# Four small shifts of work in a fused decoder layer: longer FFN passes at a branch, six key tiles ahead, one more turn copied by ScalarE, one more head squared by VectorE

## The chip, the cores and the metric

The kernel runs on one core of one Trainium2 chip, in float32. The metric is the device time of one execution in microseconds, the median of several runs.

## The reference, cut to what matters

One decoder layer over x of shape (4, 1024, 256), with four batches. Each line below is computed for each batch.

```
x = x + Attn(LN(x))       # 16 heads of width 16, weights of attention exp(-arccosh(1 + 2|q-k|^2 / ((1-|q|^2)(1-|k|^2))))
x = x + Cross(LN(x), ctx) # 16 heads of width 64, 77 keys of the context, softmax
x = x + FFN(LN(x))        # one of 8 experts, chosen per batch from the mean of LN(x); 256 -> 1024 -> 256 with relu
```

With u = cosh argument, exp(-arccosh(u)) = u - sqrt(u^2 - 1). The kernel gets the u part of all keys from one small matrix (`Gm`) and has to compute sqrt(z^2 - 1), with z >= 1, for each pair of query and key.

## The kernel before, in words

**Attention in quads.** The 1024 x 1024 scores of 16 heads are cut into 64 quads per batch (q = 0 to 63): four heads, 128 keys, 512 queries. TensorE writes the four heads' scores of a quad into four PSUM banks (`scores`, L1301). Each head then needs z = max(s, 0) + 1 and z squared. ScalarE squares the first head straight from PSUM (`square`, L532); in every fourth quad (q % 4 == 3, `second_by_scalar`) it takes the second head in the same instruction, in the other quads VectorE does the second head in two instructions, L889 (z, from PSUM) and L896 (z times z, in SBUF). VectorE also makes z of heads three and four (L891), and GpSimd squares these in SBUF (L416). ScalarE takes the root of all four heads (`take_root`, L540), two quads late. TensorE then adds root times v into bank 6 (`weigh`, L1316). TensorE may start the scores of quad q + 1 only when banks 0 and 1 of quad q have been read: it waits for `squared` of quad q and, where VectorE did the second head, for `z_second`.

VectorE's order inside a quad is: L889, L891, L896, then one step of the normalisation of the sums of eight quads (`acc_out` when q % 8 is 3, `recip` at 4, `share`, L784, at 7, `back`, L793, at 8), then `beside`. `share` reads two tiles in SBUF.

**What runs beside the quads.** In batches 1 to 3 the FFN of the batch before is cut into parts of TensorE, which `beside` puts behind the scores of chosen quads: 32 hidden slots (`hidden_beside`, L1242) and then 32 output parts (`y_beside`, L1269). Hidden slots 0 to 3 stand at quad 0. Each slot is one 128 x 128 x 512 product, issued as four matmuls of 32 output rows each. Each float32 matmul shows as two records, with two weight loads. The second layer norm's first tiles are normalised by GpSimd in quads 49 to 52 (L408), transposed by TensorE at quads 53 and 55 (`TURN_AT`, L1158), and ScalarE copies them out (`xT_out`, L487).

**The jump.** Whether the norms allow the quick path is known only at run time, from a flag. TensorE reads the flag after the second of the four `Gm` products (L1224), runs `scores(0)` and `beside(0)`, and then meets `pe.If(fast == 0)`: in the quick path it branches over the whole general path. Before the hidden slots of quad 0 it waits for `g_ready` (L744).

**The front of the next batch.** At the end of a batch, q and k of the next one are turned into the layout of `kq` in 16 turns (`front_turns`, L1209): four transposes into one of four banks, then a copy. Even turns are copied by ScalarE (L513), odd ones by VectorE (L733). Turn n waits for the copy of turn n - 4.

**The exchange (cross attention).** Eight query tiles t. For each: scores against the folded keys into banks 0 to 3 (`x_scores`, L1388), on VectorE the maximum (L952) and the shift (L957), on ScalarE exp (L605), on VectorE the sum, its reciprocal and the product (L964, L966, L968), ten transposes (`x_turn`, L1411), three copies by ScalarE (`p_out`, L599), ten key tiles of `x_weigh` (L1425), two records each. The scores of tile t + 1 wait for the shift of tile t. At t = 6 the sums of tile 5, the sixth exchange, take key tiles 0 to 3 ahead of the scores of tile 7, and tiles 4 to 9 follow those scores. The sums of tile 6 use bank 3 and wait for the shift of tile 7.

No planner decides the order; each engine's queue is written out by hand, and semaphores tie them.

Of the kernel before, what the change touches and what calls it, by code (L numbers as in the profile page):

```python
# [19 lines left out]
def decoder_layer(nc, x, ctx_in, wq, wk, wv, wo, Wq, Wk, Wv, Wo, bo, Wr, br, W1, b1, W2, b2, out):  # L20
# [7 lines left out]
    E, _, FF = W1.shape  # L28
    T = N // P
    CT = C // P  # L30
    G = H // 4
# [7 lines left out]
    PT = -(-NKEY // P)  # L39
# [8 lines left out]
    with ctx:  # L48
# [132 lines left out]
        def x_piece(t, i):  # L181
            return PS[:, (4, 5, 7 if t else 4)[i], :]

        def x_place(t):
            return PS[:, 3 if t == T - 2 else 6, 0:C]

# [4 lines left out]
        TURN_AT = (53, 55)  # L191
        NORM_AT = 49

        def hidden_slots(q):
            return ((0, 1, 2, 3), (4, 5), (6,), (7,))[q] if q < 4 else (q + 3, q + 4) if q < 28 and q % 2 else ()

        def hidden_place(f):
            return PS[:, 6 if f == 1 else 7, :]
# [20 lines left out]
            return 2 + 2 * (q % 2)  # L219

        def second_by_scalar(q):
            return q % 4 == 3

        def by_vector(q):
            return sum(not second_by_scalar(i) for i in range(q))
# [3 lines left out]
            x_in=16, presets=2, f_stats=1, f_std=1, f_xhat=T, f_tr=TH, f_xt=TH,  # L229
            qk=TH, v=T, squares=TH, qk_out=TH, norm=TH, shrink=TH, scales=TH, v_out=T,  # L230
            nlow=1, nlowT=1, flag=1, scaled=2,
            turned=4 * G, turn_s=2 * G, turn_v=2 * G, gmat=G, g_ready=G,
            scored=QUADS, squared=QUADS, z_second=by_vector(QUADS), z_pair=QUADS, z_sq_pair=QUADS,
            z_sq_second=by_vector(QUADS), rooted=QUADS, pv=QUADS,
            acc_out=HALVES, inverse=HALVES, shared=HALVES, o_ready=2 * GP - 1 + 4,
# [19 lines left out]
        def after(eng, name, n, b):  # L255
            assert 0 < n <= PER[name]
            eng.wait_ge(sem[name], PER[name] * b + n)
# [16 lines left out]
        TURNS = [(w, g, half) for half in range(2) for w in (1, 0) for g in range(G)]  # L274

        def turn_place(n):
            return PS[:, (6, 7, 2, 3)[n % 4], :]

        def after_turned(eng, n, b):
            after(eng, "turn_s", (n + 1) // 2, b)  # L280
            if n >= 2:
                after(eng, "turn_v", n // 2, b)

        def pair_banks(p):
            return PS[:, 2 + 2 * (p % 2):4 + 2 * (p % 2), :]
# [156 lines left out]
        def _(act):  # L442
# [8 lines left out]
            for i in range(2 * HP):  # L451
# [4 lines left out]
            turned = ([(WqT[:, 2 * i:2 * i + 2, :], 4 + i) for i in range(4)]  # L456
                      + [(wqkvT[:, :, i * C:(i + 1) * C], i) for i in range(3)]
                      + [(woT[:, :, :], 3)])
# [49 lines left out]
                                   ACT.Copy).then_inc(sem["v_out"], 1)  # L508

            def front_turned(b):  # L510
                for n, (w, g, half) in list(enumerate(TURNS))[0::2]:
                    after(act, "turned", n + 1, b)
                    act.activation((qT, kT)[w][:, g, half * 512:(half + 1) * 512], turn_place(n), ACT.Copy  # L513
                                   ).then_inc(sem["turn_s"], 1)
# [146 lines left out]
        def _(dve):  # L661
# [66 lines left out]
                                  norms[:, :, 1, :, :].rearrange("p t g j -> p t (g j)"), -1.0, 1.0, ALU.mult, ALU.add)  # L728

            def front_turned(b, half):  # L730
                for n, (w, g, _) in list(enumerate(TURNS))[half * 2 * G + 1:(half + 1) * 2 * G:2]:
                    after(dve, "turned", n + 1, b)
                    dve.tensor_copy((qT, kT)[w][:, g, half * 512:(half + 1) * 512], turn_place(n)  # L733
                                    ).then_inc(sem["turn_v"], 1)
# [339 lines left out]
        def _(pe):  # L1074
# [9 lines left out]
            for i in range(2 * HP):  # L1084
# [8 lines left out]
                w, hp = (Wk_sb, Wv_sb)[i // HP], i % HP  # L1093
# [141 lines left out]
            def hidden_part(b, s, bank, groups=1):  # L1235
                f, c = s // 2, s % 2
                ft, half = f // 2, f % 2
                if half == 0 and c == 0 and ft in (0, W1_FIRST):
                    after(pe, "w1_in" if ft else "w1_first_in", 16, b)
                n = P // groups  # L1240
                for j in range(groups):
                    mm = pe.matmul(bank[j * n:(j + 1) * n, :], W1_sb[:, c, ft * P + j * n:ft * P + (j + 1) * n],  # L1242
                                   xT[:, c, half * 512:(half + 1) * 512], start=(c == 0), stop=(c == CT - 1),
                                   skip_group_check=groups > 1)
                if c == CT - 1:
                    mm.then_inc(sem["h_prod"], 1)

            def hidden_beside(b, s):
                if s % 2 == 0:
                    f = s // 2  # L1250
                    if f == 0:
                        after(pe, "b1_out", 1, b)
                    elif f == 2:
                        after(pe, "h_act", 1, b)
                        after(pe, "h_dve", 1, b)
                    elif f > 2:
                        after(pe, "h_act" if f % 2 else "h_dve", (f + 1) // 2, b)
                hidden_part(b, s, hidden_place(s // 2), 4)

            def hidden_done(b):  # L1260
                after(pe, "w2_in", PER["w2_in"], b)
# [21 lines left out]
            def batch(b):  # L1283
# [99 lines left out]
                def x_scores(t, chunks=range(4)):  # L1383
                    if t >= 1:
                        after(pe, "shifted", t, b)
                    for i in chunks:
                        for c in range(CT):
                            last = pe.matmul(PS[:, i, 0:4 * NK], xT[:, c, t * P:(t + 1) * P],  # L1388
                                             Mb[:, c, 4 * i * NK:4 * (i + 1) * NK],
                                             start=(c == 0), stop=(c == CT - 1))  # L1390
                    if i == 3:
                        last.then_inc(sem["xsc"], 1)
# [22 lines left out]
                def x_weigh(t, keys=range(PT)):  # L1415
                    for k in keys:
                        n = P if k < PT - 1 else LAST
                        if k % 4 == 0:
                            after(pe, "pt_out", 3 * t + k // 4 + 1, b)
                        if k == 0:  # L1420
                            if t == T - 2:
                                after(pe, "shifted", T, b)
                            else:
                                after(pe, "x_res", min(t, T - 2), b) if t else after(pe, "o_res", 3, b)
                        last = pe.matmul(x_place(t), pT[0:n, t % 2, k, :], Nb[0:n, k, :],  # L1425
                                         start=(k == 0), stop=(k == PT - 1))
                    if k == PT - 1:
                        last.then_inc(sem["xo"], 1)
# [62 lines left out]
                for t in range(3, T):  # L1491
                    if t == TH:
                        after(pe, "xt", TH, b)
                    x_scores(t, range(3))
                    if t < T - 1:
                        x_turn(t - 1, range(1))
                    x_scores(t, range(3, 4))
                    if t == T - 1:
                        x_weigh(t - 2, range(4, PT))
                    x_turn(t - 1, range(3) if t == T - 1 else range(1, 3))  # L1500
                    x_weigh(t - 1, range(4) if t == T - 2 else range(PT))
                after(pe, "shifted", T, b)
                x_turn(T - 1)
                if b + 1 < B:
# [32 lines left out]
            for b in range(B):  # L1537
                batch(b)
# [44 lines left out]
```

## Time and profile before

| | us |
|---|---|
| median of 3 runs | 1398.29 (1398.21 to 1398.56) |
| the profiled execution | 1400.48 |
| its span | 1398.6 |
| mean granted clock of TensorE, share of full | 0.991 |
| PE busy | 1345.8 |
| DVE busy | 1029.0 |
| ACT busy | 864.0 |
| POOL busy | 617.8 |

PE is TensorE's matmuls, PEld its weight loads, DVE VectorE, ACT ScalarE, POOL GpSimd, SP the engine that issues the transfers. A row of the timeline gives the start and the duration in us, the engine, the source line, the operation with its shapes and the count of merged instructions. A bracket gives the idle time of the engine before it and what ended that idle time; "issue" is idle time for which the profile shows no wait.

### The profile page before, as it was taken

The numbers are of one execution on the slowest core, as the hardware profiler recorded it, in microseconds if no ns is written. First come the engines' busy times: TensorE is split into PE (matmuls) and PEld (weight loads), VectorE is DVE, ScalarE is ACT, GpSimd is POOL, SyncE is SP. The second block draws the span as 40 slices with busy tenths as digits, with TensorE's granted clock in tenths as the row PEclk, the third lists the DMA queues.
The fourth block names the chain that finished last, engine by engine and source line by source line (L and its number), as shares of the span: only waits on it lengthen the run. The fifth ranks groups of instructions, "written<-read, shape, count | busy, mean of one in ns | idle before, by whom it ended". The sixth has DMA issues, their size and how long they took to land.

```text
span 1398.6 us, 23927 instructions
## 1 busy us (share of the span) xinstructions
PE 1345.8 (96%) x9744; PEld 682.8 (49%) x9744; DVE 1029.0 (74%) x1576; ACT 864.0 (62%) x900; POOL 617.8 (44%) x334
## 2 busy tenths in 40 slices
PE   7999999899999999999999999999999999999979
PEld 5672222487732233377652233368772233358737
DVE  1568999778758888777867878877868788967721
ACT  4539998633458888832448888842438888853310
POOL 1118898400148778600128867810107876930010
PEclk9999999999999999999999999999999999999989
DMA  6830000000300000010030000010040000000010
GB/s 172 270 124 1 2 1 1 2 0 1 128 12 1 2 1 16 2 46 1 6 133 1 1 2 16 2 47 0 1 138 2 1 1 16 1 17 1 1 64 30
DMA packets 38554, 44.24 MB, mean 32 GB/s; under 512 B 5633, under 2 KB 35545, under 8 KB 38425
## 3 DMA queue, kind: packets, MB, share of 16 engines
q1 hardware_dynamic: 38425, 42.48, 9.3%
q8 instruction: 86, 1.41, 0.4%
q14 instruction: 43, 0.35, 0.1%
HBM read 28.18 MB, written 14.29 MB: 30 GB/s over the span
## 4 chain that ended last, share of the span: by engine, by line
PE 84%; ACT 5%; issue 5%; DVE 4%; POOL 2%; DMA 0%; ACTq 0%; SPq 0%; DVEq 0%
PE PS L1301 16%; PE PS L1316 13%; PE PS L1388 10%; PE PS L1425 10%; PE PS L1269 8%; PE PS L1242 8%; PE PS L1180 4%; PE PS L1411 2%; PE PS L1312 2%; ACT arena_t L532 2%; PE PS L1329 2%; PE PS L1224 2%; ACT arena_t L540 2%; PE PS L1209 1%; PE PS L1095 1%
## 5 line engine op out<-in xcount | busy, mean ns | idle before, releaser
L416 POOL TENSOR_TENSOR arena_t<-arena_t 128x1024 f32<-128x1024 f32 x256 | 556.3, 2177 | 306.1 <-DVE arena_t L891 303.5
L540 ACT ACTIVATE arena_t<-arena_t 128x2048 f32<-128x2048 f32 x256 | 487.9, 1909 | 1.3 <-POOL arena_t L416 0.6
L891 DVE TENSOR_SCALAR arena_t<-PS 128x1024 f32<-128x1024 f32 x256 | 311.0, 1215 | 18.7 <-PE PS L1301 18.6
L1301 PE MATMUL PS<-kq 18*128 18x512 f32 x2048 | 292.6, 640 | 22.5 <-ACT arena_t L532 12.6
L532 ACT ACTIVATE arena_t<-PS 128x512 f32<-128x512 f32 (+1 forms) x256 | 181.0, 707 | 133.7 <-PE PS L1301 129.6
L1316 PE MATMUL PS<-arena_t,v_aug 128*32 128x512 f32 x2048 | 253.5, 599 | 2.8 <-ACT arena_t L540 2.8
L889 DVE TENSOR_SCALAR arena_t<-PS 128x512 f32<-128x512 f32 x192 | 131.8, 686 | 95.6 <-PE PS L1301 94.3
L1301 PEld LDWEIGHTS PS<-kq 18*128 18x128 f32 x2048 | 80.7, 183 | 210.6 <-issue 117.5
L392 POOL MEMSET arena_a<- 128x3328 f32 (+1 forms) x8 | 14.7, 1834 | 306.1 <-PE PS L1425 253.3
L1425 PE MATMUL PS<-arena_m,arena_a 128*128 128x256 f32 (+1 forms) x640 | 144.8, 380 | 0.4
L1388 PE MATMUL PS<-arena_m,x_xT 128*128 128x308 f32 x512 | 141.4, 424 | 2.5 <-DVE arena_t L957 2.5
L599 ACT ACTIVATE arena_a<-PS 128x512 f32<-128x512 f32 (+1 forms) x96 | 46.1, 524 | 153.8 <-PE PS L1411 153.6
L1316 PEld LDWEIGHTS PS<-arena_t,v_aug 128*32 128x32 f32 x2048 | 54.2, 109 | 171.4 <-issue 122.6
L896 DVE TENSOR_TENSOR arena_t<-arena_t 128x512 f32<-128x512 f32 x192 | 134.2, 699 | 0.0
L1242 PE MATMUL PS<-x_xT,arena_w 128*32 128x512 f32 (+1 forms) x832 | 124.9, 609 | 3.9 <-DMA arena_w<-in_L_ffn_W_dram 3.9
L1425 PEld LDWEIGHTS PS<-arena_m,arena_a 128*128 128x128 f32 (+1 forms) x640 | 119.0, 190 | 17.3 <-ACT arena_a L599 1.9
L1269 PE MATMUL PS<-arena_w,arena_a 128*32 128x256 f32 (+1 forms) x1664 | 121.6, 381 | 0.0
L1388 PEld LDWEIGHTS PS<-arena_m,x_xT 128*128 128x128 f32 x512 | 95.2, 190 | 36.4 <-DVE arena_t L957 4.1
L1269 PEld LDWEIGHTS PS<-arena_w,arena_a 128*32 128x32 f32 (+1 forms) x1664 | 69.7, 116 | 66.7 <-issue 37.7
L605 ACT ACTIVATE arena_t<-arena_t 128x1232 f32<-128x1232 f32 x32 | 39.4, 1231 | 61.9 <-DVE arena_t L957 61.8
L1242 PEld LDWEIGHTS PS<-x_xT,arena_w 128*32 128x32 f32 (+1 forms) x832 | 33.4, 117 | 85.9 <-issue 77.3
L964 DVE TENSOR_REDUCE psumr<-arena_t 128x16 f32<-128x1232 f32 x32 | 45.7, 1428 | 31.4 <-ACT arena_t L605 31.4
(118 smaller groups left out, 1240.8 us busy)
## 6 DMA issues: line engine op xcount, KB each, us to landing
arena_m<-m_cols_dram SPq DMA_DIRECT2D x4, 1232.0 KB
arena_m<-n_rows_dram SPq DMA_DIRECT2D x4, 1152.0 KB
arena_w<-in_L_ffn_W_dram SPq DMA_DIRECT2D x4, 1024.0 KB, 8.9
arena_w<-in_L_ffn_W_dram SPq DMA_DIRECT2D x4, 896.0 KB, 5.1
m_cols_dram<-kq SPq DMA_DIRECT2D x4, 616.0 KB, 6.3
n_rows_dram<-kq SPq DMA_DIRECT2D x8, 308.0 KB
m_cols_dram<-arena_t SPq DMA_DIRECT2D x4, 616.0 KB, 6.6
n_rows_dram<-arena_t SPq DMA_DIRECT2D x8, 308.0 KB
```

Source lines behind the costliest of these rows:

```text
L416: pool.tensor_tensor(zt, zt, zt, ALU.mult).then_inc(sem["z_sq_pair"], 1)
L532: act.activation(root[:, q % NBUF, 0:n * QW], PS[:, 0:n, :].rearrange("p j q -> p (j q)"), ACT.Square, bias=1.0).then_inc(sem["squared"], 1)
L540: act.activation(root[:, q % NBUF, :], root[:, q % NBUF, :], ACT.Sqrt, bias=-1.0).then_inc(sem["rooted"], 1)
L889: dve.tensor_scalar(z_second, PS[:, 1, :], 0.0, 1.0, ALU.max, ALU.add).then_inc(sem["z_second"], 1)
L891: dve.tensor_scalar(root[:, q % NBUF, 2 * QW:4 * QW], PS[:, pair_bank(q):pair_bank(q) + 2, :].rearrange("p j q -> p (j q)"), 0.0, 1.0, ALU ...
L896: dve.tensor_tensor(z_second, z_second, z_second, ALU.mult).then_inc(sem["z_sq_second"], 1)
L1242: mm = pe.matmul(bank[j * n:(j + 1) * n, :], W1_sb[:, c, ft * P + j * n:ft * P + (j + 1) * n], xT[:, c, half * 512:(half + 1) * 512], star ...
L1269: last = pe.matmul(place[j * n:(j + 1) * n, :], hT[:, f, t * P + j * n:t * P + (j + 1) * n], W2_sb[:, f, :], start=(f == 0), stop=(f == FT ...
L1301: mm = pe.matmul(PS[:, bank, :], kT[j * S:j * S + NF, g, kt * P:(kt + 1) * P], qT[j * S:j * S + NF, g, qh * QW:(qh + 1) * QW], start=True, ...
L1316: mm = pe.matmul(acc[j * S:(j + 1) * S, :], v_aug[:, kt, 4 * g + j, :], root[:, q % NBUF, j * QW:(j + 1) * QW], start=False, stop=(kt == T ...
L1388: last = pe.matmul(PS[:, i, 0:4 * NK], xT[:, c, t * P:(t + 1) * P], Mb[:, c, 4 * i * NK:4 * (i + 1) * NK], start=(c == 0), stop=(c == CT - 1))
L1425: last = pe.matmul(x_place(t), pT[0:n, t % 2, k, :], Nb[0:n, k, :], start=(k == 0), stop=(k == PT - 1))
```

## The change

Five edits. (1) Hidden slots 0 to 3 are issued as one matmul of 128 output rows each (`groups` 1), the other slots stay in four. (2) At t = 6, six key tiles of tile 5's sums stand ahead of the scores of tile 7, and four behind. (3) Turn 1 is copied by ScalarE; VectorE begins with turn 3. (4) In quad 55 ScalarE squares only the first head; VectorE does the second in L889 and L896 (quad 53 was so already). (5) The counts of the semaphores follow.

```diff
+        AHEAD = 6
...
         def second_by_scalar(q):
-            return q % 4 == 3
+            return q % 4 == 3 and q not in TURN_AT
...
-            turned=4 * G, turn_s=2 * G, turn_v=2 * G, gmat=G, g_ready=G,
+            turned=4 * G, turn_s=2 * G + 1, turn_v=2 * G - 1, gmat=G, g_ready=G,
...
+        def turned_by_scalar(n):
+            return n == 1 or n % 2 == 0
+
         def after_turned(eng, n, b):
-            after(eng, "turn_s", (n + 1) // 2, b)
-            if n >= 2:
-                after(eng, "turn_v", n // 2, b)
+            by_scalar = sum(turned_by_scalar(i) for i in range(n))
+            after(eng, "turn_s", by_scalar, b)
+            if n > by_scalar:
+                after(eng, "turn_v", n - by_scalar, b)
...
-                for n, (w, g, half) in list(enumerate(TURNS))[0::2]:
+                for n, (w, g, half) in enumerate(TURNS):
+                    if not turned_by_scalar(n):
+                        continue
...
-                for n, (w, g, _) in list(enumerate(TURNS))[half * 2 * G + 1:(half + 1) * 2 * G:2]:
+                for n, (w, g, _) in list(enumerate(TURNS))[half * 2 * G:(half + 1) * 2 * G]:
+                    if turned_by_scalar(n):
+                        continue
...
-                hidden_part(b, s, hidden_place(s // 2), 4)
+                hidden_part(b, s, hidden_place(s // 2), 4 if s >= len(hidden_slots(0)) else 1)
...
-                        x_weigh(t - 2, range(4, PT))
+                        x_weigh(t - 2, range(AHEAD, PT))
                     x_turn(t - 1, range(3) if t == T - 1 else range(1, 3))
-                    x_weigh(t - 1, range(4) if t == T - 2 else range(PT))
+                    x_weigh(t - 1, range(AHEAD) if t == T - 2 else range(PT))
```

## Rows read from the trace of the kernel before

**Rows 1.** The page's first section: busy time, share of the span, instructions

```profile
PE 1345.8 (96%) x9744; PEld 682.8 (49%) x9744; DVE 1029.0 (74%) x1576; ACT 864.0 (62%) x900; POOL 617.8 (44%) x334
```

**Rows 2.** Waits of PE from 396 to 600 us: total us, times, longest

```profile
PE PS L1301 <- issue: 1.4, 1, 1.4
PE PS L1301 <- ACT arena_t L532: 1.3, 3, 0.7
```

**Rows 3.** Timeline around the jump, batches 1 and 3: start us, us, engine, line

```profile
390.97 3.64 PE L1242 MATMUL PS<-x_xT,arena_w 128*32 128x512 f32 x32
395.99 1.14 PE L1301 MATMUL PS<-kq 18*128 18x512 f32 x8 [1.37 <-issue]
...
1048.41 1.14 PE L1301 MATMUL PS<-kq 18*128 18x512 f32 x8 [1.01 <-issue]
```

**Rows 4.** Chain of waits, two pieces: start us, us, what

```profile
382.63 7.34 PE PS L1224 x64
...
1334.31 0.44 SPq L352
```

**Rows 5.** Timeline of the turns before batch 1's attention

```profile
375.16 0.60 ACT L513 ACTIVATE kq<-PS 128x512 f32<-128x512 f32 x1
376.54 1.28 DVE L733 COPY kq<-PS 128x512 f32<-128x512 f32 x2
377.37 1.50 PE L1209 MATMUL PS<-ident,arena_a 128*128 128x128 f32 x12 [0.50 <-DVE kq L733]
```

**Rows 6.** Groups by line and shape: busy us, mean ns, idle before

```profile
L889 DVE TENSOR_SCALAR arena_t<-PS 128x512 f32<-128x512 f32 x192 | 131.8, 686 | 95.6 <-PE PS L1301 94.3
L532 ACT ACTIVATE arena_t<-PS 128x512 f32<-128x512 f32 x192 | 115.3, 600 | 110.8 <-PE PS L1301 106.7
```

**Rows 7.** Timeline of batch 1 around quad 55

```profile
558.93 6.22 POOL L416 TENSOR_TENSOR arena_t<-arena_t 128x1024 f32<-128x1024 f32 x3
560.49 0.88 DVE L896 TENSOR_TENSOR arena_t<-arena_t 128x512 f32<-128x512 f32 x1
561.22 1.03 ACT L532 ACTIVATE arena_t<-PS 128x1024 f32<-128x1024 f32 x1
561.30 1.21 DVE L891 TENSOR_SCALAR arena_t<-PS 128x1024 f32<-128x1024 f32 x1
562.31 1.14 PE L1301 MATMUL PS<-kq 18*128 18x512 f32 x8 [0.69 <-ACT arena_t L532]
562.43 0.97 DVE L784 TENSOR_TENSOR pair_rows<-rows_of,recip_den 128x256 f32<-128x256 f32 x1
565.23 1.14 PE L1301 MATMUL PS<-kq 18*128 18x512 f32 x8
```

**Rows 8.** Timeline: VectorE's square and GpSimd's, side by side

```profile
392.85 0.68 DVE L896 TENSOR_TENSOR arena_t<-arena_t 128x512 f32<-128x512 f32 x1
393.01 2.27 POOL L416 TENSOR_TENSOR arena_t<-arena_t 128x1024 f32<-128x1024 f32 x1 [39.15 <-DVE arena_t L891]
...
555.87 1.89 POOL L416 TENSOR_TENSOR arena_t<-arena_t 128x1024 f32<-128x1024 f32 x1
```

**Rows 9.** One line's instructions: duration in ns, least, median, most

```profile
L784 DVE TENSOR_TENSOR pair_rows<-rows_of,recip_den x32: 412/454/1029, 137.4 to 1244.3; 128x256 f32<-128x256 f32 x32
```

**Rows 10.** Timeline of batch 0, quad 58

```profile
245.11 1.14 PE L1301 MATMUL PS<-kq 18*128 18x512 f32 x8 [0.58 <-ACT arena_t L532]
```

**Rows 11.** Timeline of the last exchange tiles, batch 1, then batch 3

```profile
658.54 4.42 PE L1388 MATMUL PS<-arena_m,x_xT 128*128 128x308 f32 x16 [0.62 <-DVE arena_t L957]
663.68 1.44 DVE L952 TENSOR_REDUCE pmax<-PS 128x16 f32<-128x1232 f32 x1
671.64 1.29 PE L1411 MATMUL PS<-ident,arena_t 128*128 128x128 f32 x10 [0.34 <-issue]
...
1313.51 1.44 DVE L952 TENSOR_REDUCE pmax<-PS 128x16 f32<-128x1232 f32 x1
1317.19 4.59 PE L1425 MATMUL PS<-arena_m,arena_a 128*128 128x256 f32 x20
```

## The prediction, made before the changed kernel was run

> **What bounds the kernel now.** The page's first section comes first: PE is busy for 1345.8 of 1398.6 us of span [rows 1]. An edit therefore pays only where it closes one of PE's few gaps, and costs only where it opens one. The waits of PE tell which gaps there are: in the quad loop of batch 1, from 396 to 600 us, the jump leaves 1.4 us (its gap begins just before 396) and three waits for L532 1.3 us in all, the longest 0.7 us, and nothing else [rows 2]. So after the jump a batch of the second kind (batches 1 to 3, with FFN parts) runs at PE's pace, and what is won at its start should be kept to its end. The timelines of the four places that the diff touches then give each gap and what ends it [rows 3, 5, 7, 11]. In batch 0 the quads have no FFN parts beside them and mostly run at the pace of ACT and POOL; there only a shift of the whole batch counts.
>
> **1. The jump (three batches).** PE ends the parts of quad 0 about 394.6 and starts the next scores at 395.99, after 1.37 us idle; batch 3 shows 1.01 us [rows 3]; the middle batch I put between, at 1.1. The sum of the gaps is 3.5 us. The edit issues 4 matmuls in place of 16. The time of the array stays: four 32-row matmuls run side by side, 32 records in 3.64 us [rows 3], which is 8 passes of 0.43 us, and 8 long passes are as long; I cost that at nothing (an error of 0.1 us a batch either way is thinkable). What changes is how much work the array has left when the sequencer comes to the branch. Both ends: if the sequencer runs only directly ahead of the array, it reaches the branch as late as before and the gain is 0; if it can place some instructions ahead, the same number of places covers four times as much time as before, and all of 3.5 us can go. One row pair speaks for places ahead: the flag is read between the second and third `Gm` product, such a read takes about 0.44 us on SP, and PE runs the 64 records of the products in 7.34 us without a gap [rows 4], 0.115 us a record; so at least four records lay ahead. At four records the old form covers about one pass (0.43 us), the new form four (1.7 us), 1.3 us more: nearly each whole gap. A far deeper queue gains less, since then the branch was met early already, soon after the parts were let go, at or before 390.97 [rows 3], and what is left is the jump's own length; 32 weight loads and 32 matmuls fewer in front of it, less their new 8 and 8, at about 0.02 us each is some 0.9 us a batch. I take 3.0 us, bounds 0 and 3.5. No instruction is moved past another; the copy of the first two hidden banks (ACT and DVE) still comes before quad 1's slots need it.
>
> The Trainium skill (Advanced Engine Details and Errata, Engine Queue Depths) gives TensorE's queue as 64 instructions. By that the deep case holds, and as an estimate from that page the jump would gain some 2.6 us instead of 3.0 and the kernel would come to 1397.0.
>
> **2. The turns (four batches).** PE waits 0.50 us for L733, the copy of turn 1: DVE is busy with the scales and comes to it only at 376.54, and its two copies take 1.28 us [rows 5]. ACT starts turn 0's copy at 375.16 [rows 5], and a copy blocks it for some 0.5 us, so it can have turn 1 done by 376.3, before PE asks at 376.8. ACT's extra 0.6 us is covered, since it next waits for PE anyway; turn 2's copy moves to 376.2, still before PE needs it at 377.2. DVE starts with turn 3 at 376.54 and ends it at 377.2, where it was 377.8; PE needs it at 377.6. The gap goes whole and nothing else is late next: 4 x 0.5 = 2.0 us (bounds 1.2, if another copy is late by 0.2 in each, and 2.0).
>
> **3. Six key tiles ahead.** In batches 0 to 2 the end of this stretch is set by DVE: it starts the last maximum at 663.68, behind its own queue, and then works through to the product that PE's turn at 671.64 waits for [rows 11]. Two key tiles ahead are 4 records of about 0.22 us (20 in the 4.59 us of a row that ends with its last record's tail), 0.87 us, into a gap of 0.62 us before the scores of tile 7 at 658.54. These scores end 0.25 us later, about 663.3, still before 663.68. Gain 0. In batch 3 DVE has no statistics of a next batch to do: its maximum starts at 1313.51 with the end of the scores, so it comes 0.23 us later; but the sums of tile 6, at 1317.19 [rows 11], stood behind tile 5's last six key tiles and the turn, and these end 0.6 us earlier. The new limit is the shift of tile 7, at 1313.5 + 0.23 + 2.9 = 1316.65, so they start about 0.5 us earlier, and so does the rest of the kernel behind them. Sum: 0.5 us gained (bounds 0.2 lost, if the later maximum decides, and 0.6).
>
> **4. VectorE's head in quad 55 (four batches).** On ACT the square falls from 1.03 us to 0.60 [rows 6, 7]. Scores of quad 56 waited for it at 562.31 with 0.69 us idle [rows 7]. DVE's new L889 (0.69 us) can run from 561.30 to 561.99, so these scores may start at 562.02: 0.29 us earlier. Against that DVE gets 0.69 + 0.68 us of work in a stretch where it had no gap, and the new L896 lands directly ahead of `share` (L784). Both read two tiles in SBUF, and POOL is behind: its three L416 fill 558.93 to 565.15 [rows 7]. The rows show that these instructions keep each other out. `share` takes 0.41 us alone and up to 1.03 us [rows 9], 0.97 us here [rows 7]; L896 takes 0.88 us here against 0.68; and L416 takes 1.89 us alone, but 2.27 us when it starts 0.16 us after an L896 [rows 8], as if it started to read 0.54 us after that L896 did. VectorE's next instruction starts only 0.60 us after it. So POOL comes in between. Step by step: L889 561.30, L891 561.90, L896 563.03; POOL's L416 of quad 55 is ready at 563.2, takes its place at 563.57 and holds it for about 1.75 us; `share`, up at 563.63, reads only from 565.31; L889 of quad 56 starts 0.35 us later and ends at 566.35; the scores of quad 57 start at 566.4, where they started at 565.3 [rows 7]. That is 1.1 us lost in place of 0.29 won, and from there PE sets the pace again, so the loss stays. In batch 0 the same delay meets a PE that already waits 0.58 us for ACT before quad 58 [rows 10]; 1.1 - 0.6 = 0.5 us is left. Sum: 3 x 1.1 + 0.5 = 3.8 us lost. The other end: if `share` gets in ahead of POOL, L889 of quad 56 is in time, three batches gain 0.29 us each and batch 0 loses some 0.3 us, because POOL is later there: 0.6 us gained. Bounds: 0.6 gained, 5.3 lost (1.5 in each of three batches and 0.8). I take 3.8, as the nearest rows (0.54 against 0.60 us) put POOL first.
>
> The Trainium skill (SBUF — State Buffer, Who interferes with whom) says that a DVE instruction with two SBUF inputs contends with a GpSimd instruction that reads SBUF, and that issue order decides who blocks. It speaks against this edit: L416 is issued ahead of `share`. The trace agrees as far as it goes (0.97 us for 0.41), but it has no L784 directly behind an L896.
>
> **The sum.** -3.0 - 2.0 - 0.5 + 3.8 = -1.7 us. Made against the profiled execution (1400.48 us, span 1398.6) it gives 1398.8; the median of the runs stands 2.2 us below that execution, so the forecast for the median is 1398.29 - 1.7 = 1396.6 us. What a measurement here can tell from no change is about 0.2%, 2.8 us.
>
> **The rivals.**
> (A) Forecast, POOL comes between: 1396.6 (own range 1394.5 to 1398.5).
> (B) `share` keeps its place, or POOL's wait costs nothing: -3.0 - 2.0 - 0.5 - 0.6 = -6.1, 1392.2 us. For it: the margin is 0.06 us only, and whether a waiting POOL is served between two VectorE instructions of this kind is in no row. Against it: L416's 2.27 us.
> (C) The jump gains nothing, with POOL between: -2.5 + 3.8 = +1.3, 1399.6 us. For it: weight loads of the parts are issued just ahead of use all along. Against it: the hidden flag read.
> (D) Slower: the late `share` puts the following VectorE square into a running L416 too, so each batch is blocked twice. A second block costs up to one L416, 1.9 us, in each of four batches: -1.7 + 7.6 = +5.9, 1404.2 us. It turns the sign from 0.45 us a batch on (1.7 / 4) and shows above 0.2% from 1.1 us a batch. Against it: the next L416 waits for its own L891 and so starts behind the L896 beside it.
>
> **How the numbers follow.** A 0.55, of which 0.12 lies beyond 0.2% faster; B 0.28; C 0.10; D 0.05; the 0.02 left I put to slower. Faster 0.12 + 0.28 = 0.40, same 0.43 + 0.10 = 0.53, slower 0.07. The range takes in B and C: 1391.5 to 1400.2.
>
> **What would show it.** Jump: the gap before scores of quad 1 under 0.4 us in all three batches; unchanged gaps refute the step. Turns: no wait for L733 before turn 5. Key tiles: the turn of tile 7 in batches 0 to 2 still waits at the same distance from DVE's maximum, the 0.62 us gap before the scores of tile 7 is gone, and batch 3 is 0.5 us shorter. Quad 55: L784 at about 2.1 us and PE idle by some 1.4 us before the scores of quad 57; an L784 under 1.1 us with no such gap means B. A gap of PE at any other place would make the forecast wrong.

## The result: 2.4 us slower, and where the time went

The changed kernel takes 1401.07 us (median of 15 runs, 1399.42 to 1406.12) against 1398.69 us before (15 runs, 1396.44 to 1402.89): ratio 1.0021, 95% interval 1.0013 to 1.0029. The forecast was 1396.6 us with a range up to 1400.2, so the result lies outside it. The profiled execution took 1401.63 us with a span of 1399.8 us and a mean granted clock of 0.989 (before 0.991).

First the page's first section, and the waits of PE in the stretch of [rows 2]:

```profile
PE 1347.6 (96%) x9672; PEld 691.3 (49%) x9672; DVE 1035.2 (74%) x1580; ACT 865.2 (62%) x904; POOL 618.9 (44%) x334
```

```profile
PE PS L1312 <- issue: 1.4, 1, 1.4
PE PS L1312 <- ACT arena_t L541: 1.0, 3, 0.5
```

PE has 72 records fewer than in [rows 1] (12 matmuls fewer at the jump of three batches, two records each), yet it is 1.8 us longer busy: a first hint at a slower clock. The waits look like [rows 2], but it is another gap. (Lines of the changed kernel stand 7 to 11 higher: scores L1312, weigh L1327, hidden L1253, y L1280, VectorE's z L900, z of two heads L902, its square L907, `share` L795, GpSimd's square L423, ScalarE's square L541.)

**The jump.** PE's timeline, batches 1 and 3:

```profile
394.53 3.70 PE L1253 MATMUL PS<-x_xT,arena_w 128*128 128x512 f32 x8
398.16 1.14 PE L1312 MATMUL PS<-kq 18*128 18x512 f32 x8
...
1047.58 1.14 PE L1312 MATMUL PS<-kq 18*128 18x512 f32 x8
```

The four long passes take 3.70 us where the sixteen took 3.64 [rows 3], and no scores row has a bracket, in batch 2 neither: the gaps of 1.37, 1.13 (batch 2) and 1.01 us are gone whole.

**The turns and the key tiles.** PE's timeline of the turns before batch 1, then of the last exchange tiles of batch 0 and of batch 3:

```profile
378.77 3.66 PE L1220 MATMUL PS<-ident,arena_a 128*128 128x128 f32 x32
...
335.39 4.34 PE L1399 MATMUL PS<-arena_m,x_xT 128*128 128x308 f32 x16
343.52 2.83 PE L1436 MATMUL PS<-arena_m,arena_a 128*128 128x256 f32 x12 [0.96 <-DVE arena_t L968]
...
1318.59 4.56 PE L1436 MATMUL PS<-arena_m,arena_a 128*128 128x256 f32 x20 [0.28 <-DVE arena_t L968]
```

The first eight turns run as one row of 32 without the 0.50 us of [rows 5]. The scores of tile 7 (335.39) wait no more; in batches 0 to 2 the time stands again behind the turn of tile 6, where PE now waits 0.96 us for VectorE's shift (L957 before, L968 here).

**Quad 55.** All engines of batch 1 around quad 55, the place of [rows 7]:

```profile
559.21 6.53 POOL L423 TENSOR_TENSOR arena_t<-arena_t 128x1024 f32<-128x1024 f32 x3
561.58 0.68 DVE L900 TENSOR_SCALAR arena_t<-PS 128x512 f32<-128x512 f32 x1
562.36 1.14 PE L1312 MATMUL PS<-kq 18*128 18x512 f32 x8 [0.46 <-ACT arena_t L541]
563.31 0.68 DVE L907 TENSOR_TENSOR arena_t<-arena_t 128x512 f32<-128x512 f32 x1
563.91 2.11 DVE L795 TENSOR_TENSOR pair_rows<-rows_of,recip_den 128x256 f32<-128x256 f32 x1
565.94 0.68 DVE L900 TENSOR_SCALAR arena_t<-PS 128x512 f32<-128x512 f32 x1
566.72 1.14 PE L1312 MATMUL PS<-kq 18*128 18x512 f32 x8 [1.37 <-issue]
567.83 2.27 POOL L423 TENSOR_TENSOR arena_t<-arena_t 128x1024 f32<-128x1024 f32 x1 [2.09 <-DVE arena_t L902]
```

`share` takes 2.11 us (0.97 before), the next L900 comes late, and PE is idle for 1.37 us ahead of quad 57. Quad 57 now starts 4.36 us after quad 56; before it was 565.23 - 562.31 = 2.92 us [rows 7]. Against these 1.44 us stand 0.23 that the wait ahead of quad 56 got shorter (0.46 for 0.69). "issue" is a false name here: the scores start 0.10 us after L900's end, which they wait for.

**Batch 0.** There the same quads look different. PE's timeline of before, quads 55 to 58:

```profile
236.28 1.14 PE L1301 MATMUL PS<-kq 18*128 18x512 f32 x8 [0.60 <-ACT arena_t L532]
...
239.55 1.14 PE L1301 MATMUL PS<-kq 18*128 18x512 f32 x8 [0.55 <-ACT arena_t L532]
...
242.39 1.14 PE L1301 MATMUL PS<-kq 18*128 18x512 f32 x8 [0.71 <-ACT arena_t L532]
```

Quad 58 follows at 245.11 [rows 10]. After, the same quads with the other engines' rows that decide:

```profile
238.03 1.14 PE L1312 MATMUL PS<-kq 18*128 18x512 f32 x8 [0.60 <-ACT arena_t L541]
...
240.68 1.14 PE L1312 MATMUL PS<-kq 18*128 18x512 f32 x8
...
241.60 2.11 DVE L795 TENSOR_TENSOR pair_rows<-rows_of,recip_den 128x256 f32<-128x256 f32 x1
...
243.50 0.59 ACT L541 ACTIVATE arena_t<-PS 128x512 f32<-128x512 f32 x1
243.63 0.68 DVE L900 TENSOR_SCALAR arena_t<-PS 128x512 f32<-128x512 f32 x1
...
244.41 1.63 PE L1312 MATMUL PS<-kq 18*128 18x512 f32 x8 [1.59 <-ACT arena_t L541]
245.97 1.94 PE L1327 MATMUL PS<-arena_t,v_aug 128*32 128x512 f32 x8
247.84 2.09 PE L1312 MATMUL PS<-kq 18*128 18x512 f32 x8
```

Quad 56 starts without a wait, since ScalarE squares one head only. But ScalarE is the one that sets the pace in batch 0: its square for quad 56 (243.50) ends at 244.09, and VectorE's late L900 at 244.31. L900 is thus the last of the two, though the bracket names ScalarE, but only by 0.22 us: ScalarE's square alone would keep PE waiting for most of it. So PE waits once for 1.59 us where it waited for 0.55 and 0.71 us. In starts of quads that costs little (quad 55 to quad 57 takes 6.38 us, before 6.11). What follows costs more: the scores take 2.09 us instead of 1.14, so TensorE runs at half of its clock. The windows of before and of after, one fence each (us, then busy us and records of PE, PEld, DVE, ACT, POOL, then granted clock, DMA share, GB/s):

```profile
244.00:252.00 8.00, 7.07 (x60) 1.73 (x56) 7.90 (x11) 8.00 (x9) 7.29 (x4) 1.00 0.00 0
```

```profile
244.00:252.00 8.00, 7.59 (x36) 1.54 (x40) 6.96 (x10) 6.29 (x6) 6.11 (x4) 0.57 0.00 0
```

PE is busier (7.59 us against 7.07) and does 36 records in place of 60: the granted clock is 0.57, near 1.2 GHz, where before it was 2.4 GHz.

**Stage by stage.** From the first front turn to the first exchange scores, in us (worked out from the timelines):

| | batch 0 | batch 1 | batch 2 | batch 3 | first turn at |
|---|---|---|---|---|---|
| before | 184.22 | 218.97 | 216.82 | 216.70 | 81.75 |
| after | 184.90 | 216.21 | 216.20 | 217.84 | 85.28 |

The exchange and front between two batches take 108.5 us in both, the tail 154.59 and 153.77. The stages and the tail together give 2.4 us of gain in this pair of profiles; the later first turn takes 3.5 us, and the experiments show that the first turn scatters from execution to execution. The two figures of batch 0 are not like for like. Before, the clock fell once more near that batch's own jump (granted clock 0.66 from 106 to 111 us, 1.00 there after), and quad 1 to quad 55 took 139.75 us where it took 138.10 after. Without these 1.65 us batch 0 lost 2.3 us in this pair, not 0.7.

### The profile page after: what moved, and what is told of

Read it like the earlier page. It is cut to its first block, busy times and chain, and to the rows that moved or that the text cites. A ratio compares the mean times of both kernels' runs of the same rounds, so it can differ in the third digit from the quotient of the medians.

```text
span 1399.8 us, 23783 instructions
## 1 busy us (share of the span) xinstructions
PE 1347.6 (96%) x9672; PEld 691.3 (49%) x9672; DVE 1035.2 (74%) x1580; ACT 865.2 (62%) x904; POOL 618.9 (44%) x334
## 4 chain that ended last, share of the span: by engine, by line
PE 86%; ACT 5%; issue 5%; DVE 2%; POOL 2%; DMA 0%; ACTq 0%; SPq 0%; DVEq 0%
PE PS L1312 16%; PE PS L1327 13%; PE PS L1436 10%; PE PS L1399 9%; PE PS L1280 8%; PE PS L1253 8%; PE PS L1191 4%; PE PS L1422 2%; PE PS L1323 2%; PE PS L1340 2%; PE PS L1235 2%; ACT arena_t L541 2%; PE PS L1220 2%; PE PS L1200 2%; ACT arena_t L549 2%
## 5 line engine op out<-in xcount | busy, mean ns | idle before, releaser
L423 POOL TENSOR_TENSOR arena_t<-arena_t 128x1024 f32<-128x1024 f32 x256 | 557.4, 2182 | 305.1 <-DVE arena_t L902 302.4
L902 DVE TENSOR_SCALAR arena_t<-PS 128x1024 f32<-128x1024 f32 x256 | 311.2, 1216 | 18.5 <-PE PS L1312 18.5
L1312 PE MATMUL PS<-kq 18*128 18x512 f32 x2048 | 294.3, 644 | 22.4 <-ACT arena_t L541 11.8
L541 ACT ACTIVATE arena_t<-PS 128x512 f32<-128x512 f32 (+1 forms) x256 | 179.1, 700 | 137.3 <-PE PS L1312 132.9
L1327 PE MATMUL PS<-arena_t,v_aug 128*32 128x512 f32 x2048 | 254.6, 602 | 2.8 <-ACT arena_t L549 2.8
L900 DVE TENSOR_SCALAR arena_t<-PS 128x512 f32<-128x512 f32 x196 | 134.5, 686 | 88.8 <-PE PS L1312 87.8
L1312 PEld LDWEIGHTS PS<-kq 18*128 18x128 f32 x2048 | 81.6, 184 | 210.6 <-issue 122.5
L1327 PEld LDWEIGHTS PS<-arena_t,v_aug 128*32 128x32 f32 x2048 | 54.4, 109 | 172.0 <-issue 124.0
L907 DVE TENSOR_TENSOR arena_t<-arena_t 128x512 f32<-128x512 f32 x196 | 136.4, 696 | 0.0
L1253 PE MATMUL PS<-x_xT,arena_w 128*32 128x512 f32 (+1 forms) x760 | 123.1, 603 | 3.8 <-DMA arena_w<-in_L_ffn_W_dram 3.8
L1280 PE MATMUL PS<-arena_w,arena_a 128*32 128x256 f32 (+1 forms) x1664 | 122.8, 385 | 0.0
L1280 PEld LDWEIGHTS PS<-arena_w,arena_a 128*32 128x32 f32 (+1 forms) x1664 | 70.2, 117 | 67.0 <-issue 38.5
L1253 PEld LDWEIGHTS PS<-x_xT,arena_w 128*32 128x32 f32 (+1 forms) x760 | 34.5, 120 | 83.9 <-issue 75.4
```

Source lines behind the costliest of these rows:

```text
L423: pool.tensor_tensor(zt, zt, zt, ALU.mult).then_inc(sem["z_sq_pair"], 1)
L541: act.activation(root[:, q % NBUF, 0:n * QW], PS[:, 0:n, :].rearrange("p j q -> p (j q)"), ACT.Square, bias=1.0).then_inc(sem["squared"], 1)
L900: dve.tensor_scalar(z_second, PS[:, 1, :], 0.0, 1.0, ALU.max, ALU.add).then_inc(sem["z_second"], 1)
L902: dve.tensor_scalar(root[:, q % NBUF, 2 * QW:4 * QW], PS[:, pair_bank(q):pair_bank(q) + 2, :].rearrange("p j q -> p (j q)"), 0.0, 1.0, ALU ...
L907: dve.tensor_tensor(z_second, z_second, z_second, ALU.mult).then_inc(sem["z_sq_second"], 1)
L1280: last = pe.matmul(place[j * n:(j + 1) * n, :], hT[:, f, t * P + j * n:t * P + (j + 1) * n], W2_sb[:, f, :], start=(f == 0), stop=(f == FT ...
```

## The experiments

Medians in us; "ratio" is against the kernel before on the same chip. The last column is TensorE's mean granted clock over all runs, least to most (the kernel before: 0.990 to 0.995).

| kernel | runs | median | ratio (95%) | clock |
|---|---|---|---|---|
| changed | 15 | 1401.07 | 1.0021 (1.0013 to 1.0029) | 0.985 to 0.989 |
| changed, without quad 55 | 9 | 1391.91 | 0.9952 (0.9938 to 0.9966) | 0.990 to 0.994 |
| jump only | 12 | 1396.05 | 0.9971 (0.9957 to 0.9984) | 0.991 to 0.994 |
| turns only | 12 | 1397.07 | 0.9983 (0.9969 to 0.9996) | 0.990 to 0.994 |
| key tiles only | 12 | 1398.28 | 0.9995 (0.9981 to 1.0010) | 0.990 to 0.994 |
| quad 55 only | 6 | 1410.07 | 1.0075 (1.0059 to 1.0092) | 0.985 to 0.989 |
| changed, GpSimd's part of quad 55 tiny | 12 | 1399.23 | 1.0001 (0.9988 to 1.0014) | 0.985 to 0.991 |
| changed, VectorE's square first | 12 | 1398.23 | 0.9985 (0.9970 to 1.0000) | 0.989 to 0.993 |
| changed + filler, all batches | 12 | 1396.73 | 0.9987 (0.9976 to 0.9997) | 0.990 to 0.994 |
| changed + filler, batch 0 | 10 | 1398.58 | 0.9986 (0.9973 to 0.9998) | 0.990 to 0.993 |
| changed + filler, batches 1 to 3 | 10 | 1402.57 | 1.0015 (1.0001 to 1.0028) | 0.987 to 0.989 |
| changed, once more | 10 | 1402.48 | 1.0013 (1.0000 to 1.0026) | 0.985 to 0.989 |

**The parts one by one.** Without quad 55 (the other three edits stay):

```diff
-            return q % 4 == 3 and q not in TURN_AT
+            return q % 4 == 3
```

> The changed kernel with the edit of quad 55 taken back (jump, turns and key tiles stay). Theory P (port and clock: the late share opens a 1.4 us gap ahead of quad 57, and a gap of that length lets TensorE's clock fall in some batches): 4 x 1.2 us of wait and up to 5 us of slow clock go, so 5 to 9 us below the changed kernel, some 4 to 7 us below the kernel before; L784 is back at 1.0 us, and no PE gap above 0.7 us stands between the jump of batch 1 and the end of its quads. Theory S (the start: the changed program begins its first turns 3.5 us later, 85.3 for 81.8 us, whatever the edits): only some 2 us below the kernel before, with the late start still there. Theory N (none of the edits matters and the 2.9 us are noise of the chip): within 1 us of the kernel before.

Measured 1391.91 us, 7.2 us below the kernel before and 9.2 below the changed one, each a little more than expected. It is the fastest version of all. The stages take 182.42 us in batch 0 and 214.99 in each of the others, which is 1.22 us less than the 216.21 of the changed kernel's batch 1.

The jump alone, on the kernel before:

```diff
-                hidden_part(b, s, hidden_place(s // 2), 4)
+                hidden_part(b, s, hidden_place(s // 2), 4 if s >= len(hidden_slots(0)) else 1)
```

> The kernel before with the long passes of slots 0 to 3 alone. Theory P: the three gaps of 1.4, 1.1 and 1.0 us at the jump go, and with them the slow clock that followed the longest one in batch 1 (1.8 us there): 3.5 to 5.5 us below the kernel before, more in executions where more than one gap was followed by a slow clock. Rival (the instruction count is what counts, the clock plays no part): 3.5 us and no more. Theory S (late start comes with any change of the program): 0 to 2 us, with the first turns at 85 us.

Measured 1396.05, 3.0 us below its 1399.1 us of before: just under the 3.5 to 5.5 us of theory P, and nearest to the rival's 3.5 us. Its profile has no gap at the jump in any batch, and its first turn stands at 86.69 us: later than in the changed kernel, though its edit acts only long after it. The later start in the changed kernel's profile is thus no part of the change.

The turns alone (the diff of the change for `turned_by_scalar` and the two counts), and the key tiles alone (`AHEAD = 6`):

> The kernel before with turn 1 copied by ScalarE alone. Forecast step: the four gaps of 0.50 us go, nothing else moves: 2.0 us faster, batches from first turn to first exchange scores 0.5 us shorter each. Rival: the copy order makes another turn late, 1 us or less. A shift of the jump's gap against the clock's state can add or take 2 us in single executions.

> The kernel before with six key tiles ahead alone. Forecast step: nothing in batches 0 to 2, where a gap of 0.6 us only moves behind the turn of tile 6 (and grows to 1.0 us there), 0.5 us in batch 3, where the changed kernel's tail from the first exchange scores to the end is 153.8 us for 154.6: 0.5 to 0.8 us faster. Rival: 1 us and more slower, where the clock falls behind the longer gap.

Measured 2.0 us and 0.8 us faster; the interval of the second takes in no change. The three parts give 3.0 + 2.0 + 0.8 = 5.8 us singly and 7.2 us together; the difference is about as large as the intervals.

Quad 55 alone, `and q not in TURN_AT` on the kernel before:

> The kernel before with VectorE's head in quad 55 alone. Theory P: share (L784) of quad 55 takes 2.1 us, PE idles 1.3 to 1.6 us ahead of quad 57 in all four batches, 1.2 us lost in each, and the clock falls behind some of these gaps at 1.6 to 2 us each: 5 to 10 us slower than the kernel before. Theory S: the loss is at the start, and quad 55 costs under 1 us a batch.

Measured 1410.07, 11 us slower, just above the expected span. The forecast had given this edit 3.8 us. The timeline of batch 0 shows the same single wait (1.40 us here) and half clock behind it, from 244 to 258 us.

**Which engine holds `share` up.** GpSimd's square of quad 55 was cut to one column of the 1024 of its two heads (the kernel leaves out the square of all others, so heads three and four of that quad come out wrong):

```diff
+                            if q == 55:
+                                zt = zt[:, 0:1]
```

> The changed kernel, but GpSimd's square of quad 55 covers one column of 1024 only, so heads three and four of that quad are left unsquared. VectorE's work is unchanged. Theory P (GpSimd takes the port between L896 and share): share takes 0.42 us again, the gap ahead of quad 57 shrinks from 1.4 us to 0.4 us or less, and the kernel is 4 to 9 us faster than the changed one. Rival L (VectorE simply has 1.4 us too much to do in this stretch, whoever holds the port): share is short, but the gap stays at 0.9 us or more and the gain is below 2 us.

VectorE's and PE's timeline of this kernel in batch 1:

```profile
566.06 0.68 DVE L909 TENSOR_TENSOR arena_t<-arena_t 128x512 f32<-128x512 f32 x1
566.66 0.41 DVE L797 TENSOR_TENSOR pair_rows<-rows_of,recip_den 128x256 f32<-128x256 f32 x1
566.99 0.68 DVE L902 TENSOR_SCALAR arena_t<-PS 128x512 f32<-128x512 f32 x1
568.03 1.14 PE L1314 MATMUL PS<-kq 18*128 18x512 f32 x8
```

`share` is back at 0.41 us behind the same L909, and quad 57 follows with no gap: it was GpSimd's square of quad 55 that held `share`. Batches 1 to 3 fall to 214.77 us, 0.22 us below the kernel without the edit (the forecast's gain of 0.29 us, once nothing is in the way). Batches 1 to 3 together are thus 4.3 us shorter. The whole kernel gained only 1.8 us (2.8 by the ratios), below the 4 to 9 expected. Batch 0 didn't change its waits: there GpSimd is one more square behind, `share` took 2.11 us at 238.61, the wait was 1.60 us and the clock fell, and in this profile it stayed low for some 17 us, so that batch 0 took 190.41 us. Whether that makes up the whole difference is not shown; the medians leave it open.

Second test: VectorE squares its head of quad 55 before it makes z of heads three and four (L896 ahead of L891), so that `share` no longer follows a square.

> The changed kernel with VectorE's square of the second head in quad 55 put ahead of its z of heads three and four, so that share no longer stands directly behind it. Same work, other order. Theory P (whoever comes first keeps the port for a whole instruction): now the square waits for GpSimd's square of quad 54 (up to 1.8 us in place of 0.68), share takes 0.42 us, the gap ahead of quad 57 is 0.5 to 1.0 us in batches 1 to 3, with no slow clock behind it: 2 to 6 us faster than the changed kernel, still slower than the one without the edit of quad 55. Rival L (too much work on VectorE, whatever the order): gap and time as in the changed kernel within 1 us.

VectorE and PE in batch 1:

```profile
564.99 1.67 DVE L904 TENSOR_TENSOR arena_t<-arena_t 128x512 f32<-128x512 f32 x1
...
567.71 0.41 DVE L795 TENSOR_TENSOR pair_rows<-rows_of,recip_den 128x256 f32<-128x256 f32 x1
568.82 1.14 PE L1317 MATMUL PS<-kq 18*128 18x512 f32 x8 [0.77 <-DVE arena_t L900]
```

Now the square waits inside itself (1.67 us for 0.68), `share` is short, and PE's gap is 0.77 instead of 1.37 us; batches 1 to 3 take 215.60 us. GpSimd holds up whichever of VectorE's two-input instructions stands behind its own. The kernel is 2.8 us faster than the changed one, as expected. Batch 0 keeps its single wait of 1.59 us here, with half clock behind it.

**The clock.** Three matmuls without a use were put behind quad 56, into a bank that is free there:

```diff
+                            if q == 56:
+                                after(pe, "xt", 2, b)
+                                for _ in range(3):
+                                    pe.matmul(PS[:, 7, 0:C], ident[:, :], woT[:, 0, :], start=True, stop=True)
```

> The changed kernel with three more matmuls of TensorE behind quad 56 in each batch, written to a bank that the next part overwrites (about 1.3 us of work into the gap ahead of quad 57, which was 1.4 to 1.6 us). The waits stay as they are: share still 2.1 us, quad 57 still late by 1.2 us. Theory P (a part of the loss is slow clock that follows the gap): no stretch below full clock in 244 to 258 us, nor behind quad 57 of the later batches, and the kernel is 3 to 6 us faster than the changed one, though it does more work. Rival W (the loss is the wait alone): as the changed kernel or up to 0.5 us slower.

PE in batch 1 of this kernel:

```profile
562.63 1.56 PE L1488 MATMUL PS<-woT,ident 128*128 128x256 f32 x6
564.12 1.14 PE L1312 MATMUL PS<-kq 18*128 18x512 f32 x8
```

The filler covers the gap and adds nothing: batches 1 to 3 take 216.25 us as before it, `share` is still 2.11 us. Yet the kernel is 4.3 us faster, with more work. That leaves the clock, and the next three kernels, run together, ask in which batch. Filler with `and b == 0`, filler with `and b > 0`, and the changed kernel itself:

> The changed kernel, with three extra TensorE matmuls (about 1.6 us of work without a use, into a free bank) behind the scores and parts of quad 56 in batch 0 alone. It asks which batch the falls of the clock behind quad 55 are paid in. Theory P (batch 0's one wait of 1.59 us in place of two of 0.55 and 0.71 us sends the clock to half for some 8 us): the half clock at 244 to 252 us goes, about 2.5 to 3 us; median 2 to 3.5 us below the changed kernel's 1401.1, so about 1398.2. Rival S (the falls behind the 1.37 us gaps of batches 1 to 3 carry most of it): no more than 1 us below, about 1400.3. Rival N (the filler of all four batches helped by something other than the clock): nothing here, 1401.1.

> The changed kernel, with the same three extra TensorE matmuls behind quad 56 in batches 1, 2 and 3 alone, into the gap of 1.37 us ahead of quad 57. Theory P (a minor share; the clock falls behind such a gap in about one of three): 0.8 to 2 us below the changed kernel's 1401.1, about 1399.7, and batch 0 keeps its half clock at 244 to 252 us. Rival S (most of it is paid here): 3 to 4 us below, about 1397.5. The sum of this gain and of that of the kernel with the filler in batch 0 alone should come to the 4.3 us of the filler in all four.

> The changed kernel itself once more, on the same chip as the two others, as their reference, and with a second profile. Theory P: median 1400 to 1402 us, ratio to the kernel before about 1.002; half clock again at 244 to 252 us; quad 57 of batches 1 to 3 again behind a gap of 1.4 us; the first turn at another time than the 85.3 us of the first profile (81.6 to 86.7 in the others). Rival: the first turn again at 85.3 us or later, which would mean that the changed kernel's start is longer by some 3 us.

Measured 1398.58, 1402.57 and 1402.48 us: the filler gains 3.9 us in batch 0, a little above the expected 2 to 3.5, and nothing that shows in the other three, where 0.8 to 2 were expected (each ratio is known to about 1.8 us, so 0.8 can't be ruled out). Their sum agrees with the 4.3 us of the filler in all four. The window behind the wait, in the changed kernel's second profile and then with the filler in batch 0:

```profile
244.00:252.00 8.00, 7.37 (x36) 1.78 (x40) 7.46 (x10) 6.67 (x6) 6.60 (x4) 0.61 0.00 0
252.00:260.00 8.00, 8.00 (x40) 1.31 (x32) 4.59 (x7) 5.34 (x5) 4.39 (x3) 0.54 0.00 0
```

```profile
244.00:252.00 8.00, 7.11 (x54) 2.76 (x50) 8.00 (x9) 6.86 (x8) 7.70 (x4) 1.00 0.00 0
252.00:260.00 8.00, 7.60 (x64) 1.71 (x58) 7.60 (x11) 8.00 (x7) 7.33 (x4) 1.00 0.01 2
```

The slow stretch lasts twice as long in this second profile as in the first: by the granted clock some 13.6 us at half clock (6.2 and 7.4 in the two windows) against 6.9. Its batch 0 takes 189.72 us against 184.59 with the filler. This profile is of the slowest of its ten runs (1403.50 us), with the latest first turn of all. PE's rows with the filler in batch 0:

```profile
241.99 1.14 PE L1312 MATMUL PS<-kq 18*128 18x512 f32 x8 [0.61 <-ACT arena_t L541]
...
244.64 1.14 PE L1312 MATMUL PS<-kq 18*128 18x512 f32 x8
...
247.62 1.56 PE L1488 MATMUL PS<-woT,ident 128*128 128x256 f32 x6 [0.85 <-ACT x_xT L494]
249.11 1.14 PE L1312 MATMUL PS<-kq 18*128 18x512 f32 x8
...
251.30 1.14 PE L1312 MATMUL PS<-kq 18*128 18x512 f32 x8
```

The wait is split by the filler, 0.85 us are left, and no row is slow. Quad 55 to quad 58 takes 9.31 us; before it was 245.11 - 236.28 = 8.83. So quad 55 costs 0.5 us in batch 0 once the clock stays up.

Over all thirteen profiles: six have the long wait ahead of quad 57 of batch 0 (1.40 to 1.60 us), and all six show half clock behind it. Seven don't have it, and none of them shows half clock there: the two waits are 0.55 and 0.71 us in three of them, 0.27 and 0.99 in two, and two have the filler. In the 25 runs of the changed kernel the mean clock was never above 0.989, in those with the filler in batch 0 never below 0.990. Two kernels that have the long wait in their profile, GpSimd's part tiny and VectorE's square first, reach 0.991 and 0.993 in single runs, so the clock may not fall behind such a wait in every execution.

The second profile settles the start as well: first turn at 83.71 us. Over all thirteen profiles it stands between 81.6 and 87.6 us, whichever edits are in.

## Why the prediction was wrong, step by step

- **What bounds the kernel.** Right for the waits, incomplete for the time: PE's busy time was read as a constant and every gap priced at its length. PE's busy time rose by 1.8 us with fewer records. By its own sign, a gap at any other place, the forecast also failed twice: at the 1.59 us ahead of quad 57 in batch 0, and at the 0.96 us behind the turn of tile 6 in batches 0 to 2, which costs nothing.
- **The jump** (3.0 us forecast). The size is right: three gaps gone, 3.5 us in the timelines (the upper bound), 3.0 us by medians. The reason given for it, four records ahead of the array, is not, so the size is in part luck. The profile has the branch itself; batch 1 before, then after (ns, then its start in us):

```profile
L1441 PEldq COMPARE_BRANCH  x1: 3867/3867/3867, 391.9 to 391.9; - x1
L1452 PEldq COMPARE_BRANCH  x1: 3530/3530/3530, 393.9 to 393.9; - x1
```

Before, the branch begins at 391.87 us, 0.90 us after the first part and with 20 of the 32 matmuls still to start, and takes 3.87 us. It ends at 395.74 us, 0.24 us ahead of the late scores: 0.90 + 3.87 + 0.24 - 3.64 = 1.37 us. After, it begins at 393.93 us, 0.60 us before the first part (394.53), and ends at 397.46 us, under the 3.70 us of parts. So the gap is the part of a long branch that the parts don't cover. That is the forecast's case of a deep queue, which put the gain at 0.9 us a batch; but the branch moved 1.5 us ahead against the parts, enough for each whole gap. In all four batches of the thirteen profiles it takes 3.3 to 4.5 us.

  The gap of 1.37 us in batch 1 had a second cost that the forecast passed over. PE's timeline of before, right behind it:

```profile
397.06 3.76 PE L1242 MATMUL PS<-x_xT,arena_w 128*32 128x512 f32 x16
```

The same 16 records take 1.92 us after the change. It was in the trace of before: granted clock 0.72 from 396 to 402 us. The forecast's estimate from the Trainium skill (Advanced Engine Details and Errata, Engine Queue Depths) was 2.6 us, as part of each gap would stay as the jump's own length; nothing of it stayed.
- **The turns** (2.0). Right: no wait for the copy before turn 5, 2.0 us measured.
- **The key tiles** (0 in batches 0 to 2, 0.5 in batch 3). Right for the gap that went and for batch 3; the whole kernel gained 0.8 us, which can't be told from 0.5.
- **Quad 55, batches 1 to 3** (1.1 us each). Right, mechanism and size: L896 then `share` with GpSimd between them, 2.11 us forecast as "about 2.1", PE idle 1.37 us forecast as 1.4, 1.22 us more than without the edit. The other order in "`share` keeps its place" didn't come. The rule of the Trainium skill (SBUF — State Buffer, Who interferes with whom), that a VectorE instruction with two SBUF inputs contends with a GpSimd one that reads SBUF, held here: with GpSimd's competing square away `share` takes 0.41 us, with it 2.11.
- **Quad 55, batch 0** (0.5 us). This step failed. 0.5 us is what the waits cost (0.48 measured with the clock kept up). But the step carried the delay of batches 1 to 3 over and subtracted one wait of PE from it, as if only the sum of the waits counted. It left out that quad 56 would start earlier while ScalarE kept its pace, and didn't say where PE would then stand idle. Two waits of 0.55 and 0.71 us became one of 1.59, and TensorE's clock halved behind it in all six profiles with that wait. That is 3.9 us by the filler in batch 0, a term that the forecast put at nothing.
- **The whole sum.** The result is 4.5 us above the forecast (1396.6), and the parts partly cancel. The edit of quad 55 cost 9.2 us (1401.07 - 1391.91) where the forecast had 3.8; the other three gained 7.2 where it had 5.5. Of the 9.2 us, 3 x 1.22 + 0.5 are waits and 3.9 the clock in batch 0, 8.1 in all; the 1.1 left are inside the intervals.
- **The rivals.** Rival C's total (1399.6) came nearest, by luck: its jump that gains nothing is refuted. Rival D (1404.2) too had the sign, but not the reason: VectorE's square behind the late `share` takes 0.68 us (L907 at 567.67 in batch 1), so no second block came. No rival had the clock in it.

What stays open: behind the 1.37 us wait in batches 1 to 3 the clock fell in some cases only. PE in batch 3, the changed kernel's first profile, then its second:

```profile
1216.13 1.14 PE L1312 MATMUL PS<-kq 18*128 18x512 f32 x8 [1.37 <-issue]
1217.20 3.19 PE L1280 MATMUL PS<-arena_w,arena_a 128*32 128x256 f32 x32
```

```profile
1219.42 1.14 PE L1312 MATMUL PS<-kq 18*128 18x512 f32 x8 [1.37 <-issue]
1220.49 1.93 PE L1280 MATMUL PS<-arena_w,arena_a 128*32 128x256 f32 x32
```

With the half clock the same 32 records take 3.19 us, without it 1.93. It fell in one of three batches, none of three, one of three (filler in batch 0) and two of three (quad 55 only). What decides between these was not found; the filler there gained nothing in the median. Nor was it found why the stretch at half clock in batch 0 is once 7 and once 14 us long.

## What to carry to other kernels

Price an idle stretch of TensorE by its length and by the rows behind it: look whether they take twice their usual time in the trace that you have, and do so for each gap that an edit closes or makes. Where another engine sets the pace, taking one of its waits away can move the idle time to the next wait, and one long wait can cost several times what two short ones do (here 0.5 us of waiting and 3.9 us of slow clock). If a branch stands behind a stretch of TensorE's work, ask whether that work covers the branch's whole length. Don't place a VectorE instruction with two SBUF inputs directly behind another one while GpSimd has such work queued, as GpSimd got in between here and kept VectorE out for some 1.7 us of its 1.9 (2.11 us against 0.41).

## What the runs showed of the hardware that was not expected

- Work without a use made the kernel faster: three matmuls of 1.56 us together in batch 0 gave 3.9 us back, by keeping the granted clock at 1.00 where it had been 0.54 to 0.61.
- The stretch at half clock behind the same wait differs in length between executions of one kernel: some 7 us in one profile of the changed kernel, some 14 us in the other, with 184.90 and 189.72 us for the batch.
- The taken branch over the general path takes 3.3 to 4.5 us. Four matmuls of 128 output rows hide it wholly, though sixteen of 32 rows and the same 3.6 to 3.7 us of array time left 1.0 to 1.4 us open: with them it began 1.5 us later against the work that hides it.
